# Layer 1's q and k rows turned by transposing DMAs, with new instruction orders, in a two-layer transformer kernel

## The edit

In layer 1 (jobs 2 and 3) the turns 0 to 3 and keeps 0 to 3 are gone. SyncE's queue issues four transposing DMAs per job instead, each from 128 x 1024 f16 of q_rows or k_rows in SBUF to kT or qT in SBUF (256 KB). Layer 0 keeps its TensorE passes, and so do turns 4 to 7 of both layers. The orders of all engines are new. `warm` steps were 39, all in the first part; they are 38 there, placed later on average, and 10 more follow: 6 after a01.score.5, 2 after a10.qkv.1, 2 in a11's scores.

The list of TensorE is cut to the parts around the change; the lists of the other engines are left out, and so are the matching waits of the engines that copied.

```diff
+DMA_JOBS = (2, 3)
 ORDER = {
     "PE": """
-        b01.proj.1 a10.qkv.0 a10.qkv.1 f01.turn_x.0 a10.qkv.2 a10.turn.0 a10.qkv.3 f01.fc.0 f01.fc.1
-        a10.turn.1 a10.turn.2 a10.turn.3 f01.fc.2 a10.score.0 a10.score.1 f01.fc.3 a10.score.2 a10.score.3
...
-        b10.st.10 b10.st.11 a11.turn_x.0 b10.values.2 b10.st.12 b10.st.13 a11.qkv.0 b10.st.14 a11.qkv.1
-        a11.qkv.2 a11.qkv.3 a11.turn.0 b10.st.15 a11.turn.1 a11.turn.2 a11.turn.3 b10.values.3 a11.score.0
-        a11.score.1 b10.heads.0 a11.score.2 a11.score.3 a11.score.4 b10.on_turn.0 a11.score.5 b10.proj.0
...
+        b00.proj.1 a01.score.4 a01.turn.4 a01.score.5 c00.warm.1 c00.warm.1 a01.score.6 b01.st.0 a01.score.7
+        b01.st.1 a01.score.8 f00.turn_x.0 c00.warm.1 b01.st.2 a01.score.9 c00.warm.1 b01.st.3 c00.warm.1
+        c00.warm.1 f00.fc.0 a01.turn.5 f00.fc.1
...
+        a10.qkv.0 a10.qkv.1 c00.warm.2 f01.turn_x.0 a10.qkv.2 c00.warm.2 f01.fc.0 f01.fc.1 a10.qkv.3
+        f01.fc.2 f01.fc.3 a10.score.0 a10.score.1 f01.fc.4 a10.score.2 a10.score.3 a10.score.4 f01.fc.5
...
+        a10.turn.7 b10.st.6 b10.st.7 a11.turn_x.0 b10.values.1 a11.qkv.0 a11.qkv.1 b10.st.8 b10.st.9
+        b10.st.10 a11.qkv.2 a11.qkv.3 b10.st.11 b10.st.12 b10.st.13 b10.st.14 b10.st.15 b10.values.2
+        b10.values.3 a11.score.0 a11.score.1 b10.heads.0 a11.score.2 a11.score.3 b10.on_turn.0 a11.score.4
...
+        def by_dma(job):
+            return sum(j < job for j in DMA_JOBS)
+        def by_pe(job):
+            return job - by_dma(job)
+        def turned_base(job):
+            return 8 * by_pe(job) + 4 * by_dma(job)
+        def rows_free(eng, job):
+            after(eng, "a_rows_turned", turned_base(job))
+            if by_dma(job):
+                eng.wait_ge(sem("a_kT"), 16 * TT * by_dma(job))
+                for t in range(TT):
+                    eng.wait_ge(sem(f"a_qT{t}"), 16 * by_dma(job))
...
+            for job in DMA_JOBS:
+                s, done = job % SEQS, by_dma(job)
+                for t in range(TT):
+                    sp.wait_ge(sem("a_rows"), 4 * job + 2 * (t + 1))
+                    if t == 0:
+                        after(sp, "b_done", TT * (job - 1))
+                    for dst, src, signal in ((kT, k_rows, "a_kT"), (qT, q_rows, f"a_qT{t}")):
+                        sp.dma_start_transpose(dst[s][:, :, t * P:(t + 1) * P], src[:, t].rearrange("p h c -> p (h c)")).then_inc(
+                            sem(signal), 16)
...
                 if kind == "warm":
                     pe.wait_ge(sem("idle_made"), 1)
+                    after(pe, "b_done", TT * n)
...
                 elif kind == "score":
                     if n == 0:
-                        for m in range(3):
-                            pe.wait_ge(sem(f"a_keep{m}"), job + 1)
+                        if job in DMA_JOBS:
+                            pe.wait_ge(sem("a_kT"), 16 * TT * (by_dma(job) + 1))
+                            pe.wait_ge(sem("a_qT0"), 16 * (by_dma(job) + 1))
+                        else:
+                            for m in range(3):
+                                pe.wait_ge(sem(f"a_keep{m}"), by_pe(job) + 1)
+                    if n == 1 and job in DMA_JOBS:
+                        pe.wait_ge(sem("a_v"), job + 1)
                     if n == 2:
-                        pe.wait_ge(sem("a_keep3"), job + 1)
+                        if job in DMA_JOBS:
+                            pe.wait_ge(sem("a_qT1"), 16 * (by_dma(job) + 1))
+                        else:
+                            pe.wait_ge(sem("a_keep3"), by_pe(job) + 1)
```

More of the change, by code:

```diff
@@ L66 @@
     "PE": """
-        c00.warm.0 c00.warm.0 c00.warm.0 c00.warm.0 c00.warm.0 c00.warm.0 c00.warm.0 c00.warm.0 c00.t1.0
-        c00.warm.0 c00.line.0 c00.warm.0 c00.warm.0 c00.warm.0 c00.warm.0 c00.warm.0 c00.warm.0 c00.t2.0
+        c00.warm.0 c00.warm.0 c00.warm.0 c00.warm.0 c00.warm.0 c00.warm.0 c00.t1.0 c00.warm.0 c00.warm.0
+        c00.line.0 c00.warm.0 c00.warm.0 c00.warm.0 c00.t2.0 c00.warm.0 c00.warm.0 c00.line.1 c00.warm.0
         c00.warm.0 c00.warm.0 c00.warm.0 c00.warm.0 c00.warm.0 c00.warm.0 c00.warm.0 c00.warm.0 c00.warm.0
-        c00.warm.0 c00.warm.0 c00.warm.0 c00.warm.0 c00.line.1 c00.warm.0 c00.warm.0 c00.warm.0 c00.warm.0
@@ L71 @@
[L71 to L85, removed]
@@ L86 @@
-        b01.st.15 b01.values.2 b01.values.3 b01.heads.0 a10.turn_x.0 b01.on_turn.0 b01.on_turn.1 b01.proj.0
-        b01.proj.1 a10.qkv.0 a10.qkv.1 f01.turn_x.0 a10.qkv.2 a10.turn.0 a10.qkv.3 f01.fc.0 f01.fc.1
-        a10.turn.1 a10.turn.2 a10.turn.3 f01.fc.2 a10.score.0 a10.score.1 f01.fc.3 a10.score.2 a10.score.3
-        a10.score.4 f01.fc.4 f01.fc.5 a10.turn.4 a10.score.5 b10.st.0 b10.st.1 a10.score.6 f01.fc.6
-        a10.score.7 b10.st.2 a10.score.8 f01.fc.7 a10.turn.5 a10.score.9 f01.fo.0 a10.score.10 a10.score.11
@@ L91 @@
-        b10.st.3 b10.st.4 f01.fo.1 a10.score.12 b10.st.5 b10.st.6 a10.score.13 a10.turn.6 f01.fo.2
-        a10.score.14 a10.score.15 b10.st.7 f01.fo.3 b10.st.8 b10.st.9 a10.turn.7 b10.values.0 b10.values.1
-        b10.st.10 b10.st.11 a11.turn_x.0 b10.values.2 b10.st.12 b10.st.13 a11.qkv.0 b10.st.14 a11.qkv.1
-        a11.qkv.2 a11.qkv.3 a11.turn.0 b10.st.15 a11.turn.1 a11.turn.2 a11.turn.3 b10.values.3 a11.score.0
-        a11.score.1 b10.heads.0 a11.score.2 a11.score.3 a11.score.4 b10.on_turn.0 a11.score.5 b10.proj.0
@@ L96 @@
[L96 to L100, removed]
@@ L101 @@
-        f10.fc.1 g11.turn_x.0 f10.fc.2 g11.fc.0 g11.fc.1 f10.fc.3 g11.fc.2 g11.fo.0 g11.fc.3 g11.fo.1
-        f10.fo.0 f10.fo.1 f10.fo.2 f10.fo.3 g11.fo.2 g11.fo.3
+        c00.warm.0 c00.warm.0 c00.t2.1 a00.turn_x.0 c00.warm.0 c00.warm.0 c00.warm.0 c00.warm.0 c00.warm.0
+        c00.warm.0 c00.warm.0 a00.qkv.0 c00.warm.0 a00.qkv.1 c00.warm.0 c00.line.2 a00.qkv.2 a00.qkv.3
+        c00.warm.0 c00.ada.0 a00.turn.0 c00.warm.0 c00.warm.0 a00.turn.1 a00.turn.2 c00.warm.0 a00.turn.3
+        c00.warm.0 a00.score.0 a00.score.1 c00.line.3 a00.score.2 a00.score.3 a00.score.4 c00.warm.0
@@ new lines @@
+        c00.warm.0 c00.warm.0 c00.warm.0 a00.score.5 a00.turn.4 a00.score.6 c00.warm.0 a00.score.7
+        a00.score.8 b00.st.0 c00.warm.0 b00.st.1 a00.score.9 b00.st.2 a00.turn.5 a00.score.10 b00.st.3
+        a00.score.11 b00.st.4 c00.warm.0 a00.score.12 b00.st.5 a00.score.13 a00.turn.6 a00.score.14
+        c00.warm.0 a00.score.15 b00.st.6 b00.st.7 b00.values.0 a00.turn.7 b00.st.8 b00.st.9 a01.turn_x.0
+        b00.st.10 b00.values.1 b00.st.11 a01.qkv.0 b00.st.12 b00.st.13 a01.qkv.1 b00.st.14 b00.st.15
@@ new lines @@
+        b00.values.2 a01.qkv.2 b00.values.3 a01.turn.0 a01.qkv.3 b00.heads.0 a01.turn.1 a01.turn.2
+        b00.on_turn.0 a01.turn.3 a01.score.0 b00.on_turn.1 a01.score.1 a01.score.2 b00.proj.0 a01.score.3
+        b00.proj.1 a01.score.4 a01.turn.4 a01.score.5 c00.warm.1 c00.warm.1 a01.score.6 b01.st.0 a01.score.7
+        b01.st.1 a01.score.8 f00.turn_x.0 c00.warm.1 b01.st.2 a01.score.9 c00.warm.1 b01.st.3 c00.warm.1
+        c00.warm.1 f00.fc.0 a01.turn.5 f00.fc.1 a01.score.10 a01.score.11 a01.score.12 b01.st.4 f00.fc.2
@@ new lines @@
+        b01.st.5 a01.score.13 f00.fc.3 a01.score.14 a01.score.15 b01.st.6 b01.st.7 a01.turn.6 f00.fc.4
+        f00.fc.5 b01.st.8 b01.st.9 b01.values.0 f00.fc.6 f00.fc.7 a01.turn.7 b01.st.10 b01.st.11
+        b01.values.1 f00.fo.0 b01.st.12 b01.st.13 f00.fo.1 f00.fo.2 b01.st.14 b01.st.15 f00.fo.3
+        b01.values.2 b01.values.3 b01.heads.0 a10.turn_x.0 b01.on_turn.0 b01.on_turn.1 b01.proj.0 b01.proj.1
+        a10.qkv.0 a10.qkv.1 c00.warm.2 f01.turn_x.0 a10.qkv.2 c00.warm.2 f01.fc.0 f01.fc.1 a10.qkv.3
@@ new lines @@
+        f01.fc.2 f01.fc.3 a10.score.0 a10.score.1 f01.fc.4 a10.score.2 a10.score.3 a10.score.4 f01.fc.5
+        a10.turn.4 a10.score.5 a10.score.6 f01.fc.6 b10.st.0 a10.score.7 a10.score.8 a10.score.9 b10.st.1
+        f01.fc.7 a10.turn.5 f01.fo.0 a10.score.10 b10.st.2 a10.score.11 a10.score.12 f01.fo.1 f01.fo.2
+        a10.score.13 a10.score.14 f01.fo.3 a10.turn.6 a10.score.15 b10.st.3 b10.st.4 b10.st.5 b10.values.0
+        a10.turn.7 b10.st.6 b10.st.7 a11.turn_x.0 b10.values.1 a11.qkv.0 a11.qkv.1 b10.st.8 b10.st.9
@@ new lines @@
+        b10.st.10 a11.qkv.2 a11.qkv.3 b10.st.11 b10.st.12 b10.st.13 b10.st.14 b10.st.15 b10.values.2
+        b10.values.3 a11.score.0 a11.score.1 b10.heads.0 a11.score.2 a11.score.3 b10.on_turn.0 a11.score.4
+        a11.score.5 b10.proj.0 b10.on_turn.1 b10.proj.1 a11.turn.4 a11.score.6 a11.score.7 b11.st.0 b11.st.1
+        c00.warm.3 a11.score.8 b11.st.2 a11.score.9 a11.turn.5 b11.st.3 a11.score.10 c00.warm.3 b11.st.4
+        a11.score.11 a11.score.12 b11.st.5 b11.values.0 b11.st.6 a11.score.13 a11.turn.6 a11.score.14
@@ L103 @@
+        b11.st.7 a11.score.15 b11.st.8 b11.st.9 b11.st.10 a11.turn.7 b11.st.11 b11.values.1 b11.st.12
+        b11.st.13 b11.st.14 b11.st.15 b11.values.2 b11.values.3 f10.turn_x.0 b11.heads.0 b11.on_turn.0
```

(77 more changed lines are left out.)

4 lines of the change are left out of this document (2 added, 2 removed).

## What the kernel has to compute

```python
# layer 0, conditioned by t1/t2 of cond: RMS norm, rotary q and k, SwiGLU
h = rmsnorm(x, g1) * (1 + scale1) + shift1
x = x + mha(h, w_qkv, w_ao, rope=True)
h = rmsnorm(x, g2) * (1 + scale2) + shift2
x = x + (a * silu(gate)) @ w_fo              # a, gate = split(h @ w_fc + b_fc)

# layer 1, conditioned by ada of cond: layer norm, masked attention, GELU
h = modulate(layernorm(x), shift_msa, scale_msa)
qkv = h @ qkv_w.T + qkv_b                    # q, k, v: 16 heads x 256 tokens x 16
attn = where(mask, (q @ k.T) * scale, -1e9)  # per sequence and head, 256 x 256
x = x + gate_msa * (softmax(attn) @ v @ proj_w.T + proj_b)
h = modulate(layernorm(x), shift_mlp, scale_mlp)
x = x + gate_mlp * (gelu(h @ fc1_w.T + b1) @ fc2_w.T + b2)
```

## Where the time went without the edit

| | |
|---|---|
| time, median of 3 runs | 210.29 us (209.91 to 211.05) |
| the profiled execution | 209.95 us, span of its slowest core 207.9 us |
| spans of the 8 cores | 200.3 to 207.9 us |
| PE (TensorE) busy | 184.3 us, 89% of the span |
| DVE (VectorE) busy | 145.4 us, 70% |
| ACT (ScalarE) busy | 118.5 us, 57% |
| chain that ended last, by engine | PE 61%, DVE 20%, ACT 9%, issue 5%, DMA 3% |

### Its profile

How to read it: one execution, slowest core, us unless ns; L and a number is a source line. 1 busy time by engine, 2 the same in 40 slices (tenths; PEclk the granted TensorE clock), 3 DMA queues, 4 the chain that set the end, 5 groups by cost and what they waited for, 6 DMA issues and landing times.

```text
span 207.9 us, 3960 instructions; the slowest of 8 cores (200.3 to 207.9 us)
## 1 busy us (share of the span) xinstructions
PE 184.3 (89%) x1494; PEld 113.3 (54%) x1494; DVE 145.4 (70%) x369; ACT 118.5 (57%) x236; POOL 40.5 (19%) x59
## 2 busy tenths in 40 slices
...
DMA packets 8659, 13.19 MB, mean 63 GB/s; under 512 B 2356, under 2 KB 5944, under 8 KB 8640
## 3 DMA queue, kind: packets, MB, share of 16 engines
...
## 4 chain that ended last, share of the span: by engine, by line
PE 61%; DVE 20%; ACT 9%; issue 5%; DMA 3%; POOL 1%; POOLq 0%; DVEq 0%; ACTq 0%
PE pV L992 8%; PE pF L1035 7%; PE pF L1048 6%; DVE neg_max L800 5%; PE pX L980 5%; ACT probs L544 3%; PE pF L1039 3%; PE pS L952 3%; PE pS L965 3%; DMA cond<-in_cond 3%; PE pT L952 2%; PE pX L1004 2%; PE pS L927 2%; PE pV L853 2%; PE pX L905 1%
## 5 line engine op out<-in xcount | busy, mean ns | idle before, releaser
L544 ACT ACTIVATE probs<-pX 128x512 f32<-128x512 f32 x64 | 36.2, 598 | 13.2 <-PE pX L980 10.0
L800 DVE TENSOR_REDUCE neg_max<-pS 128x2 f32<-128x512 f32 x44 | 29.3, 684 | 4.6 <-PE pS L965 3.1
L1035 PE MATMUL pF<-h_f,w_fc 128*128 128x256 f16 x160 | 25.2, 282 | 0.9 <-DVE hidden L828 0.8
L980 PE MATMUL pX<-qT,kT 64*128 64x256 f16 x128 | 21.0, 286 | 3.1 <-ACT probs L544 1.5
L992 PE MATMUL pV<-probs,v_ones 128*32 128x256 f32 x256 | 19.1, 431 | 0.4 <-ACT probs L544 0.4
L1035 PEld LDWEIGHTS pF<-h_f,w_fc 128*128 128x128 f16 x160 | 15.1, 101 | 6.2 <-DVE hidden L828 2.2
L437 POOL TENSOR_TENSOR rs_f<-rs_f,minus_half 128x2 f32<-128x2 f32 x3 | 2.1, 692 | 79.7 <-DVE rs_f L660 50.8
L965 PE MATMUL pS<-kT,qT 64*128 64x256 f16 x88 | 15.0, 284 | 2.3 <-DVE neg_max L800 1.3
L853 PE MATMUL pV<-idle 128*128 128x512 f16 x48 | 15.9, 461 | 1.1 <-DVE idle L580 1.1
L1048 PE MATMUL pF<-w_fo,hidden 128*128 128x256 f32 x64 | 15.5, 388 | 0.4 <-DVE hidden L828 0.4
L1039 PE MATMUL pF<-h_f,w_fc 128*128 128x256 f16 x80 | 15.8, 280 | 0.0
...
## 6 DMA issues: line engine op xcount, KB each, us to landing
stage_fc<-in_fc SPq DMA_DIRECT2D x6, 512.0 KB, 12.9
...
stage_fc<-in_fo SPq DMA_DIRECT2D x2, 512.0 KB, 7.7
gate<-gates_dram SPq DMA_DIRECT2D x2, 512.0 KB, 4.5
probs<-in_t SPq DMA_DIRECT2D x1, 512.0 KB, 5.1
...
```

Source lines behind the costliest of these rows:

```text
L544: act.activation(probs[:, n % PRING].rearrange("p k t -> p (k t)"), pX[n % 2][:, :], ACT.Exp, scale=SCALE).then_inc(sem("b_exp"), 1)
L800: dve.tensor_reduce(neg_max[:, t, 2 * p + e:2 * p + e + 3:2], tiles(use_bank(("score", n))[:, :]), AX.X, ALU.max, negate=True).then_inc(se ...
L980: ins = pe.matmul(pX[n % 2][:, k * TOK:(k + 1) * TOK], kT[s][rows, n // 2, k * P:(k + 1) * P], qT[s][rows, n // 2], start=True, stop=True)
L1035: pe.matmul(dst, w[:, e, k, rows], x16[:, 0, k], start=(k + e == 0), stop=False)
```

## A guess before measuring

The prediction took TensorE as the engine layer 1's order hangs on, with copies between rows and scores. Work 2.4 us off, DMA wait 3 on, clock 3.8 off: 3.2 off 210.3, or 207.0 us, range 201.5 to 215.0.

## On the chip

Change in run time: -3.7%.

The changed kernel took 202.42 us (201.44 to 202.68, 4 runs) against 210.1 us for the kernel before beside it: a ratio of 0.963, 95% interval 0.957 to 0.968, so 7.7 us less.

The account below looks back on a forecast made before the run.

Parts of the forecast that it names:

- The clock: TensorE's half-clock stretches: later idle passes and six more keep half of the 7.6 us between cores, 3.8 us off.
- The wait for the DMAs: Layer 1, between last rows and scores: scores begin some 2 us later per job, partly filled; 3 us on for both.
- The work taken off TensorE: Layer 1: four turns per job go, at most 4.9 us of TensorE, and as many copies; half on the path, 2.4 off.
- The strongest way to a slower kernel: Layer 1: transposes of 3 us or more run serially, scores about 6 us late per job, near 216 us; slower 0.36.

## Afterwards

### Why the prediction was wrong

The direction was right and the size was not: 3.2 us less were forecast, to 207.0 us (210.3 less 3.2 is 207.1), and 7.7 us less were measured, 202.42 us.

Main cause of the gain: the idle passes in their new places, which keep TensorE's clock up. With them put back to their old places and nothing else changed, the kernel took 207.41 us, so they are worth 5.0 of the 7.7 us there; moved alone in the kernel before, they gave about 3.4 us, by two executions. The other 2.7 to 4.3 us are of the new orders and the DMAs. The steps that failed are in this second part: a wait for the DMAs that never came, and new orders that had no term.

- The clock, forecast as half of the 7.6 us between the slowest and the fastest core, 3.8 us. This step held: the forecast lies between the 3.4 and the 5.0 us. In the profiled executions the drops between 35 and 80 us were on 6 of 8 cores before and on none after, and with the idle passes put back they were on all eight. The half was a guess, and it came out: the slowest core was 6.7 us behind the cores at full clock (a mean of 0.997 or more) in the median before (207.7 and 201.0 us), and 3.4 us after (200.7 and 197.3 us). Without the ten late passes alone the kernel took 206.36 us, and 5 of 8 cores dropped at 60 to 75 us. The Trainium skill, in "TensorE: Matmul & The Clock Gate", Part 1, has it that "the default state is throttled, and activity releases the throttle"; the traces agree: with the idle passes put back one core went from 1.00 to a mean of 0.66 behind a stretch of 5 us in which TensorE was busy for 3.88.
- The wait for the DMAs, forecast as 3 us on for the two jobs. This step failed: in the changed kernel TensorE waited for no transposing DMA on any of the eight cores, so the term was nothing. It was reckoned from a transfer of 512 KB that landed in 4.5 us, and from two transposes behind the last rows; one of 256 KB lands in 2.9 us, and the first scores need only one of those two. In job a11 the scores did begin 4.6 us behind the last rows against 2.6 before, the 2 us that were forecast, but by luck: TensorE was doing b10's transposed scores and values until then, and the transpose that the scores need had landed 1.4 us earlier.
- The work taken off TensorE, forecast as 2.4 us off, so that with the wait 0.6 us on was left. The sum failed in its sign. With layer 1 alone put back to TensorE's turns and its old orders, the kernel took 203.70 us, 1.3 us more than the changed one, and from the heads of b01 (the end of layer 0's attention) to the turn of f10's rows (layer 1's feed-forward part) TensorE took 73.50 us in place of 71.96, on every core whose clock held there. So turns, copies, DMAs and layer 1's new orders gave 1.5 us together. How much of it is the DMAs' stays open.
- No term for the new orders of the real work. The forecast named the orders only as the filling of the wait and a place for idle passes. Against 201.0 us before, cores at full clock took 198.9 us with layer 1 put back, so some 2.1 us are of what was left changed: the first part's orders, GpSimd's list and the idle passes (against the three such cores of the kernel before beside that run, 200.3 us, it is 1.4 us). That agrees with the lead of 1.9 us at the heads of b01, ahead of the first transposing DMA. Which order in it does this was not tried.
- The strongest way to a slower kernel, with transposes of 3 us or more one after the other and TensorE standing behind them, did not come: each lands 2.9 us after its issue, but the queue issues one every 1.3 us, so four take about 7 us from the first issue to the last landing, and the first two go out before the last rows are made. A shadow of it was real: with the DMAs alone in the old orders the kernel took 210.06 us, ratio 1.001; TensorE stood for 1.97 us behind a transpose, and the clock fell on all eight cores. The Trainium skill says in "DMA: Bandwidth & Descriptors", Rules for kernel authors, to issue a DMA early, compute, and wait late; the runs agree, as with b10's work behind the same DMAs TensorE waited for none of them and no core dropped there.
- The terms do not add. The idle passes alone gave 3.4 us and the rest of the change alone 2.7 us, 6.1 us in sum where both gave 7.7. Moved idle passes cost 1.2 us at full clock in the old orders (202.2 against 201.0 us) and nothing that shows in the new ones. A run with TensorE's turns put by hand into the new orders took 207.83 us; how much of that is the turns and how much their placing stays open.
